# Segment attention and experts: one key tile with the persistent keys inside it, values of 128 tokens per product, scatter tables built beside the expert products

### What is the reference?

```python
def segment_attention(seq, g_norm, W_qkv, W_out, pm):      # 16 heads of 64, segments of 64 tokens
    x = rms_norm(seq) * g_norm
    q, k, v = split(x @ W_qkv)
    q, k = rotate(q), rotate(k)
    # per segment: 16 persistent keys and values stand beside the segment's 64
    k = concatenate((pm[0], k), axis=-2)
    v = concatenate((pm[1], v), axis=-2)
    scores = einsum('bhid,bhjd->bhij', q, k) * dh ** -0.5
    attn = softmax(where((j < 16) | (j - 16 <= i), scores, -1e30))
    return einsum('bhij,bhjd->bhid', attn, v) @ W_out

def experts(x, Wg, W1, b1, W2, b2):                        # 8 experts, each takes its 64 best tokens
    Sm = swapaxes(softmax(x @ Wg.T), 1, 2)
    G, I = top_k(Sm, 64)
    ex = take_along_axis(x[:, None], I[..., None], axis=2)
    out = G[..., None] * (gelu(ex @ W1 + b1) @ W2 + b2)
    return zeros_like(x).at[batch, I].add(out)

x = x + experts(layernorm(x)); x = x + segment_attention(layernorm(x)); x = x + experts(layernorm(x))
```

### What does the change do?

In the segment stage the key tile K is laid out by segment with 80 columns each, 64 for the segment and 16 for the persistent keys, which GpSimd writes once; rotated keys are written into the first 64. A score matmul then has 80 columns, and the matmuls on the persistent keys are gone. Values are projected for 128 tokens at once, in every second unit; ScalarE copies rows 0 to 63 into V and rows 64 to 127 into VX, and a DMA moves those from VX down to partitions 0 to 63 of V. In the experts call one placement matmul follows each expert's first product, VectorE makes the eight tables (now all kept) during the products, and the scatter matmuls stand alone at the end. Some buffers are also shared to make room (R0 in XN; T2, SB and PR in one tile; VX in OT).

```diff
-        OS = sb("m_os", [P, 4, CH], F32R)
+        OS = sb("m_os", [P, 2 * NP2, CH], F32R)
...
+                def places(n):
+
+                    pr, c = divmod(n, 2)
+                    if n:
+                        pe.wait_ge(S["os_done"], n)
+                    nc.tensor.matmul(PB[:, 7, :], I.SEL[:, 0, pr, :], CMB[:, CH * c:CH * c + CH], start=True,
+                                     stop=True).then_inc(S["cb_ps"], 1)
+
+                def scatter(pr, c):
+                    pe.wait_ge(S["os_done"], 2 * pr + c + 1)
+                    pe.wait_ge(S["oel_done"], pr + 1)
+                    nc.tensor.matmul(PB[:, c, :], OEL[:, pr, :], OS[:, 2 * pr + c, :], start=(pr == 0), stop=False)
+                    last = nc.tensor.matmul(PB[:, c, :], OEH[:, pr, :], OS[:, 2 * pr + c, :], start=False, stop=(pr == NP2 - 1))
+                    if pr == NP2 - 1:
+                        last.then_inc(S["sc_ps"], 1)
+
                 for e in range(NE + 1):
                     if e < NE:
                         up(e)
+                        places(e)
                     if e:
                         down(e - 1)
 
-                for b in range(BATCH):
-                    for pr in range(NP2 + 1):
-                        if pr < NP2:
-                            for c in range(2):
-                                n = 2 * (NP2 * b + pr) + c
-                                if n >= 2:
-                                    pe.wait_ge(S["os_done"], n - 1)
-                                else:
-                                    pe.wait_ge(S["he_done"], FC * NE)
-                                nc.tensor.matmul(PB[:, 5 + n % 2, :], I.SEL[:, b, pr, :], CMB[:, CH * c:CH * c + CH],
-                                                 start=True, stop=True).then_inc(S["cb_ps"], 1)
-                        if pr:
-                            for c in range(2):
-                                n = 2 * (NP2 * b + pr - 1) + c
-                                pe.wait_ge(S["os_done"], n + 1)
-                                pe.wait_ge(S["oel_done"], NP2)
-                                nc.tensor.matmul(PB[:, 2 * b + c, :], OEL[:, pr - 1, :], OS[:, n % 4, :], start=(pr == 1), stop=False)
-                                nc.tensor.matmul(PB[:, 2 * b + c, :], OEH[:, pr - 1, :], OS[:, n % 4, :], start=False,
-                                                 stop=(pr == NP2)).then_inc(S["sc_ps"], 1)
...
+                for pr in range(NP2):
+                    for c in range(2):
+                        scatter(pr, c)
...
+                def one_hot(n):
+                    dve.wait_ge(S["cb_ps"], n + 1)
+                    nc.vector.tensor_scalar(OS[:, n, :], PB[:, 7, :], I.KCOL[:, 0:1], None, ALU.is_equal).then_inc(S["os_done"], 1)
+
+                one_hot(0)
                 for pr in range(NP2):
+                    for n in (2 * pr + 1, 2 * pr + 2):
+                        if n < 2 * NP2:
+                            one_hot(n)
                     dve.wait_ge(S["o_ps"], 2 * (pr + 1))
                     for b in range(BATCH):
                         col = NP2 * b + pr
...
                     nc.vector.tensor_copy(OEH[:, pr, :], OE[:, pr, 0, :]).then_inc(S["oeh_done"], 1)
                     dve.wait_ge(S["oeh_done"], pr + 1)
                     nc.vector.tensor_tensor(OEL[:, pr, :], OE[:, pr, 0, :], OEH[:, pr, :], ALU.subtract).then_inc(S["oel_done"], 1)
-                for b in range(BATCH):
-                    for pr in range(NP2):
-                        for c in range(2):
-                            n = 2 * (NP2 * b + pr) + c
-                            dve.wait_ge(S["cb_ps"], n + 1)
-                            if n >= 4:
-                                dve.wait_ge(S["sc_ps"], n - 3)
-                            nc.vector.tensor_scalar(OS[:, n % 4, :], PB[:, 5 + n % 2, :], I.KCOL[:, 0:1], None, ALU.is_equal).then_inc(S["os_done"], 1)
-                for b in range(BATCH):
-                    for c in range(2):
-                        dve.wait_ge(S["sc_ps"], 2 * NP2 * BATCH)
-                        at = slice(T * b + CH * c, T * b + CH * c + CH)
-                        nc.vector.tensor_tensor(X[:, at], X[:, at], PB[:, 2 * b + c, :], ALU.add).then_inc(S["x_done"], 1)
+                for c in range(2):
+                    dve.wait_ge(S["sc_ps"], c + 1)
+                    at = slice(CH * c, CH * c + CH)
+                    nc.vector.tensor_tensor(X[:, at], X[:, at], PB[:, c, :], ALU.add).then_inc(S["x_done"], 1)
...
-    I.K = sb("s_k", [P, HP, CH])
-
-    raw = [t[:, :, :].rearrange("p h t -> p (h t)") for t in (I.Q, I.K)]
+    I.K = sb("s_k", [P, HP, NTL, SK])
...
+        VX = OT[:, :, :, :].rearrange("p n h q -> p n (h q)")[:, :, 0:CH]
...
+            @block.sync
+            def _(sp):
+                for v in range(BCH * NTL):
+                    i = v % NTL
+                    sp.wait_ge(S["vx_done"], v + 1)
+                    if v:
+                        sp.wait_ge(S["vx_in"], 16 * v)
+                    sp.dma_start(V[0:QT, 2 * (i // 2) + 1, (i % 2) * CH:(i % 2) * CH + CH], VX[QT:P, v % 2, :]).then_inc(S["vx_in"], 16)
...
-                        t, half = i // 2, i % 2
-                        if s >= 2:
-                            pe.wait_ge(S["vev_done"], s - 1)
-                        product(PB[0:QT, 6 + s % 2, :], False, *weights(2 * P * UNITS + CH * half, CH),
-                                *tokens(CH * c + QT * t, QT)).then_inc(S["v_done"], 1)
+                        if i % 2 == 0:
+                            v, half = NTL * c + i // 2, i // 2 % 2
+                            if v >= 2:
+                                pe.wait_ge(S["vev_done"], v - 1)
+                                pe.wait_ge(S["vx_done"], v - 1)
+                            product(PB[:, 6 + v % 2, :], False, *weights(2 * P * UNITS + CH * half, CH),
+                                    *tokens(CH * c + P * (i // 4), P)).then_inc(S["v_done"], 1)
...
+                        pe.wait_ge(S["pm_done"], 1)
...
-                            nc.tensor.matmul(PB[lo:lo + DH, n % 2, SK * j:SK * j + QT],
-                                             Q[lo:lo + DH, hp, QT * t:QT * t + QT], K[lo:lo + DH, hp, QT * t:QT * t + QT],
-                                             start=False, stop=False, skip_group_check=True)
-                        for a in range(2):
-                            lo = DH * a
-                            last = nc.tensor.matmul(PB[lo:lo + DH, n % 2, SK * j + QT:SK * j + SK],
-                                                    Q[lo:lo + DH, hp, QT * t:QT * t + QT], PMK[lo:lo + DH, hp, :],
+                            last = nc.tensor.matmul(PB[lo:lo + DH, n % 2, SK * j:SK * j + SK],
+                                                    Q[lo:lo + DH, hp, QT * t:QT * t + QT], K[lo:lo + DH, hp, t, :],
                                                     start=False, stop=(j == 3), skip_group_check=True)
...
-                        pe.wait_ge(S["vev_done"], UNITS * (c + 1))
+                        pe.wait_ge(S["vev_done"], NTL * (c + 1))
+                        pe.wait_ge(S["vx_in"], 16 * NTL * (c + 1))
...
-                    for i in range(UNITS):
-                        s = UNITS * c + i
-                        act.wait_ge(S["v_done"], s + 1)
+                    for i in range(NTL):
+                        v = NTL * c + i
+                        act.wait_ge(S["v_done"], v + 1)
                         if c and i == 0:
                             act.wait_ge(S["pv_done"], UNITS * c)
-                        nc.scalar.copy(V[0:QT, i // 2, (i % 2) * CH:(i % 2) * CH + CH], PB[0:QT, 6 + s % 2, :]).then_inc(S["vev_done"], 1)
+                        nc.scalar.copy(V[0:QT, 2 * (i // 2), (i % 2) * CH:(i % 2) * CH + CH], PB[0:QT, 6 + v % 2, :]).then_inc(S["vev_done"], 1)
+                        if v >= 2:
+                            act.wait_ge(S["vx_in"], 16 * (v - 1))
+                        nc.scalar.copy(VX[QT:P, v % 2, :], PB[QT:P, 6 + v % 2, :]).then_inc(S["vx_done"], 1)
...
+                pool.wait_ge(I.S["rest_in"], 80)
+                nc.gpsimd.tensor_copy(K[:, :, :, QT:SK],
+                                      PMK[:, :, :].rearrange("p h (o k) -> p h o k", o=1).broadcast_to([P, HP, NTL, PM])).then_inc(S["pm_done"], 1)
                 for c in range(BCH):
                     for i in range(UNITS):
                         s = UNITS * c + i
                         pool.wait_ge(S["t1_done"], s + 1)
                         pool.wait_ge(S["t2_done"], s + 1)
-                        dst = (K if i % 2 else Q)[:, i // 2, :]
-                        nc.gpsimd.tensor_tensor(dst, T1[:, s % 2, :], T2[:, s % 2, :], ALU.add).then_inc(S["qk_done"], 1)
+                        dst = K[:, i // 2, :, 0:QT] if i % 2 else Q[:, i // 2, :].rearrange("p (t q) -> p t q", q=QT)
+                        nc.gpsimd.tensor_tensor(dst, T1[:, s % 2, :].rearrange("p (t q) -> p t q", q=QT),
```

(43 more changed lines are left out.)

### Where does the old version spend its time?

How to read it: one execution, slowest core, us unless ns; L and a number is a source line. 1 busy time by engine, 2 the same in 40 slices (tenths; PEclk the granted TensorE clock), 3 DMA queues, 4 the chain that set the end, 5 groups by cost and what they waited for, 6 DMA issues and landing times. The chain is left out here.

```text
span 2953.0 us, 96471 instructions; the slowest of 8 cores (2918.1 to 2953.0 us)
## 1 busy us (share of the span) xinstructions
PE 2565.5 (87%) x39794; PEld 1844.7 (62%) x39992; DVE 2101.5 (71%) x3899; ACT 1695.4 (57%) x3085; POOL 1414.6 (48%) x1526
## 2 busy tenths in 40 slices
PE   6996999999999997999689999999999689479985
PEld 3543777777777773334367777777777354247763
DVE  4774888888888853888478888888887378535545
ACT  2354777777777762465577777777776434222221
POOL 0005887878787740000397878878775000203310
PEclk8897999999999996898799999999999889677977
DMA  1003233323232221000232323233222200100000
GB/s 56 2 2 97 78 80 84 85 80 87 78 99 69 69 53 50 1 2 2 73 92 72 94 75 89 80 84 84 80 69 66 90 2 2 74 8 1 1 2 8
DMA packets 88780, 163.88 MB, mean 55 GB/s; under 512 B 20180, under 2 KB 23647, under 8 KB 86936
## 3 DMA queue, kind: packets, MB, share of 16 engines
q1 hardware_dynamic: 88344, 157.69, 19.1%
HBM read 56.23 MB, written 0.52 MB: 19 GB/s over the span
## 5 line engine op out<-in xcount | busy, mean ns | idle before, releaser
L712 POOL TENSOR_TENSOR f_t<-f_t 128x512 f32<-128x512 f32 x384 | 499.8, 1302 | 142.5 <-DVE f_t L579 136.2
L1365 ACT ACTIVATE h_e<-banks 128x1024 f32<-128x1024 f32 (+1 forms) x288 | 274.4, 978 | 261.7 <-PE banks L1264 168.0
L726 POOL TENSOR_TENSOR f_qn<-f_t,f_rn 128x512 f32<-128x512 f32 x384 | 401.4, 1045 | 16.1
L1380 DVE TENSOR_REDUCE h_nm<-banks 128x1 f32<-128x512 f32 (+3 forms) x640 | 352.3, 600 | 55.9 <-PE banks L1246 30.9
L442 ACT ACTIVATE f_sq<-banks 128x512 f32<-128x512 f32 x384 | 226.8, 591 | 162.1 <-PE banks L282 161.0
L597 DVE TENSOR_REDUCE f_nm<-banks 128x8 f32<-128x512 f32 x192 | 132.8, 692 | 250.6 <-PE banks L319 249.2
L301 PE MATMUL banks<-c_ident,f_qn 128*128 128x128 f32 x1536 | 251.2, 287 | 37.7 <-ACT f_pt L472 21.4
L576 DVE TENSOR_TENSOR f_t<-banks,f_lt 128x512 f32<-128x512 f32 x384 | 262.0, 682 | 18.8 <-ACT f_sq L442 13.4
L579 DVE TENSOR_TENSOR f_t<-banks,f_lt 128x512 f32<-128x512 f32 x384 | 261.4, 681 | 0.0
L114 POOL MEMSET f_xh<- 128x1 f32 x2 | 0.2, 98 | 534.7 <-POOLq L38 534.7
L588 DVE TENSOR_REDUCE f_ns<-f_sq 128x8 f32<-128x512 f32 x384 | 251.9, 656 | 0.0
(11 more groups left out here) (252 smaller groups left out, 5900.2 us busy)
## 6 DMA issues: line engine op xcount, KB each, us to landing
f_v<-f_vt SPq DMA_DIRECT2D x576, 128.0 KB
f_v<-f_vt SPq DMA_DIRECT2D x384, 64.0 KB
f_wraw<-in_f_wa SPq DMA_DIRECT2D x60, 256.0 KB, 3.1
f_w<-in_f_w SPq DMA_DIRECT2D x12, 533.0 KB, 4.3
f_wo<-in_f_wo SPq DMA_DIRECT2D x12, 512.0 KB, 5.3
h_stack<-in_h_stack SPq DMA_DIRECT2D x3, 1536.0 KB, 9.1
h_qs<-h_np SPq DMA_DIRECT2D x192, 1.0 KB
f_k<-in_f_wa SPq DMA_DIRECT2D x2, 1536.0 KB, 7.3
```

The lines of the kernel that those rows point to most:

```text
L712: nc.gpsimd.tensor_tensor(T3[:, n % 3, :], T1[:, n % 2, :], T2[:, n % 2, :], ALU.add).then_inc(S["t3_done"], 1)
L726: nc.gpsimd.tensor_tensor(QN[:, m % 2, :].rearrange("p (h d) -> p h d", d=DH), T3[:, m % 3, :].rearrange("p (h d) -> p h d", d=DH), RN[:, ...
L1365: nc.scalar.activation(E[:, n % EBUF, :, :, c0:FT], ps[:, :, :, c0:FT], ACT.Exp, scale=scale).then_inc(S["exp_done"], 1)
L1380: nc.vector.tensor_reduce(out=NM[:, u % RING, k, qt, 2 * a + j:2 * a + j + 1], in_=ps[:, 0:width(cq, qt, k)], axis=AX, op=ALU.max, negate= ...
```

### How fast was the old version?

| what | value |
| --- | --- |
| time, median of 3 runs | 2959.79 us (2958.35 to 2961.89) |
| profiled execution, its own time | 2954.79 us |
| its span, slowest core (6) | 2953.0 us |
| spans of the 8 cores | 2918.1 to 2953.0 us |
| mean granted TensorE clock, cores | 0.914 to 0.927 |
| busy share PE, DVE, ACT, POOL | 87%, 71%, 57%, 48% |
| segment stage, from first projection to last out-projection | about 2652.6 to 2853 us |
| last experts call, table phase | 2933.0 to 2945.4 us |

### What happened to the run time?

Run time went down by 1.4%.

The kernel after takes 2916.7 us (median of 5 runs, 2911.59 to 3153.14; the highest is of a disturbed run, which the comparison leaves out) against 2959.79 us before. The ratio is 0.9864, with a 95% interval of 0.9843 to 0.9884: about 40 us less (43 between the two medians), where 31 were forecast. The profiled execution has a span of 2914.9 us, again on core 6; the other cores end between 2875.0 and 2903.9 us.

A forecast was written before the change was run, and what follows sets the result against it. The prediction placed both effects on TensorE's path: projection 10, score phases 10 and experts calls 11 us sum to 31 us saved, giving 2929 us. The range was 2909 to 2947 us, to hold 8 times in 10.

The forecast's parts named there:

- Values of 128 tokens save 10 us: Segment-stage projection: 24 fewer 512-column matmuls per chunk, 5.6 us, less about 0.7 us; about 10 us for two chunks.
- The 0.7 us a chunk that were to come back: Projection: the chunk's last unit has no value product to cover the wait for GpSimd's last sum; about 0.7 us lost.
- The stalls that were feared from the copy through SBUF: Projection, slower side: each value copy stalls it by about 1.5 us, 24 us for sixteen; expected instead to stay hidden.
- The score phases save 10 us of work: Score phase: no separate persistent-key matmuls, 80 columns in place of 64; 5 us per chunk, 10 in all.
- what the softmax chain takes back: Score unit: maximum, subtraction, exponential, row sum, normalisation have little slack, counted as 0.28 us.
- The 0.6 us a unit at half clock: Score phase: saving per unit at half clock, where TensorE alone sets the pace for some 34 us.
- The half-clock stretch was taken as given: Score phase: some 34 us at granted clock 0.50 assumed; one of two stretches gone or doubled moves time some 14 us.
- The experts calls save 11 us: End of each experts call: sixteen scatter matmuls follow each other instead of waiting on tables; 4 to 7 us per call.
- a further stretch from denser TensorE work: Slower side: denser TensorE work draws a third half-clock stretch of 34 us, costing 14 us.
- its way to the other side: Strongest slower case: third half-clock stretch plus projection stalls from value copies, giving 2967 us; chance of slower 0.03.

### Why was the prediction right on the side and the range, and where it failed?

The main cause of the measured 40 us is that the 16-column matmuls on the persistent keys are gone from the score phase. They cost TensorE's time, and with them a fall of the clock to 1.2 GHz, half its full value, lasted 34 us at a time. Before, this befell 8 of the 16 score phases of the profile (eight cores, two chunks each) at 13.6 us each, twice on the slowest core; after, none. With the keys alone put back into matmuls of their own, 8 of 16 phases had it again and the kernel kept a ratio of only 0.9920; with these matmuls added on top of the whole change all 16 had it and the time was back at 2948.9 us, against 2953.8 for the kernel before on the same chip. As much TensorE time in repeated mask matmuls (128 rows, 320 columns) drew it in none of 16 and kept a ratio of 0.9882. So it is neither TensorE's load nor the length of a unit.

What the small matmuls change is how long a fall lasts, and not whether it comes. In the kernels with them the clock fell near the start of 43 of 64 score phases and stayed at half for 34 to 38 us each time; in the kernels without them it fell near the start of 36 of 64 and was back in under 4 us each time. In all 43 long ones it came back 1.4 to 4.7 us after the start of the phase's first out-projection, 16 passes of 128 rows by 128 columns. That these bring it back was not tried. In most cases TensorE had waited 1.5 or 2.2 us for GpSimd just before the fall; that the wait is its cause was not tried either. The prediction of 2929 us (2909 to 2947) held the measured 2916.7; point by point:

- **Values of 128 tokens save 10 us.** Right: the two projections fell from 72.9 to 62.8 us on the slowest core, 10.1 us. The 0.7 us a chunk that were to come back did: the wait for GpSimd at its end grew from 1.49 to 2.19 us. The stalls that were feared from the copy through SBUF did not come: a transfer landed 2.2 us after its issue, one is due every 3.5 us.
- **The score phases save 10 us of work, 0.35 us a unit at full clock less what the softmax chain takes back.** The step that failed in size. TensorE's part of the unit did fall by 0.34 us (2.46 to 2.12), but every second unit waits for GpSimd and lasts 2.32 to 2.34, so the mean is 2.22. Without any half clock a phase fell from 50.2 to 46.6 us. The slowest core had one of 46.6 and, with a short drop of the clock, one of 47.8: 6 us for two chunks. The 0.6 us a unit at half clock had nearly no units left to act on.
- **The half-clock stretch was taken as given.** This is the step that failed in kind. The prediction priced the phase with its 34 us at half clock as it stood, gave the loss or gain of a stretch (14 us, measured 13.6) to the range alone, and looked for its origin in dense TensorE work. With values at 64 tokens again, and so the dense projection of before, no phase of 16 had a stretch. The change took away the very matmuls with which the clock stayed down, which gave 27 us more on the slowest core than the sum had.
- **The experts calls save 11 us.** Right where the clock held: 30.5 to 25.2 us and 32.2 to 25.8 us, 11.7 in two calls. It is not all work, since the old table phase of the last call spent some 10 of its 12.4 us at half clock and the new scatter runs at full; the two parts were not separated. With this part alone the mean span of the cores fell by 12 us, but the time only to a ratio of 0.9983 (0.9951 to 1.0014), no clear gain. The prediction feared a further stretch from denser TensorE work, at 14 us, in its way to the other side; one came here, at 18. In the first call 10 of 48 core profiles with the new loop had half clock for most of the products (42 to 44 us in place of 25), and none of 16 with the old one; in the last call it was 1 of 48 and none of 16. The slowest core of the profile after was one of them, which took 18 us back.

On the slowest core of the profiles, 38 us shorter, this is 28 us of work (the experts calls' 11.7 counted in), 27 us of clock gained in the segment stage, 18 us of clock lost in the experts call, and 1 us elsewhere. The forecast had 31 us of work and no clock. The work was sized well. That the total came near as well is in part luck: two effects of the clock that the sum did not have, 27 us and 18 us, went opposite ways. The range held because it had been opened for the clock.

The Trainium skill, "TensorE: Matmul & The Clock Gate", Part 1, says that half clock is the default and that activity releases it. The traces agree at the start of a score phase after a wait, where the merged kernel is back at 1.00 some 4 us later. By that rule a busy engine would get its clock back, and there the measurement differs and decides: in the kernel before the clock stayed at half while TensorE was busy for 33.95 of 34 us. The same page, in its section on the 56 ns gap, says that matmuls never start closer than about 25 ns however few their columns. The runs agree on the mean price: added on top of the whole change, sixteen 16-column passes lengthened a unit from 2.12 to 2.55 us, 27 ns each. On single starts the measurement differs and decides: in the kernel before, two of these passes start 6 to 7 ns apart, and four take 0.09 us.

Left open: which property of the key matmuls does it (few columns, half the rows, a weight load for every 16 columns, or the mere number of matmuls) was not tried, nor was why about one first experts call in five now falls to half clock; 10 of 48 against 0 of 16 can still be chance. In those calls the clock stayed at half for 37 to 41 us in a loop without a matmul under 64 columns, so small matmuls are not the only work with which it stays down.

### What carries over to other kernels?

Where a stretch of half clock follows the same stage in several cores, look at the smallest matmuls there: folding 16 columns into a neighbour's 64 was worth 6 us of work and 27 us of clock on the slowest core. Test it with an equal amount of other TensorE work, as load alone explained nothing here. On eight cores count such stretches over all cores, because the time is that of the slowest core, and one stretch added 14 to 18 us to a core here.

### What did the runs show of the hardware?

- Granted clock stayed at 0.50 for 34 to 38 us while TensorE was busy without a break. In kernels with the separate key matmuls it happened in 27 of 48 score phases, with these added to the merged ones in 16 of 16, and in kernels without them in 0 of 64; 36 of these 64 had a drop of under 4 us near their start.
- Every one of the 43 long stretches ended 1.4 to 4.7 us after the first matmul of the phase's first out-projection (128 rows by 128 columns) had started.
- A mean of spans and the slowest span can part: the experts part alone moved the first by 12 us, and the time by a ratio within its error of 1.
- 64 rows by 80 columns cost 44 ns a pass in the score unit (0.70 us for 16), 64-column and 16-column passes together 33 ns each (1.04 us for 32): fewer and wider matmuls gained a third.
- Moving 64 by 512 values to other partitions by DMA, in step with the projection, cost the projection nothing: 30.3 us with it for a chunk, 35.2 without it and with twice the value products. Those 24 matmuls (24 x 0.23 = 5.5 us) less the 0.7 us of longer wait at the end explain the difference.
